# Context attention: the output product of three steps ago issued ahead of the score product

**Trace summary.** How to read it: one execution, slowest core, us unless ns; L and a number is a source line. 1 busy time by engine, 2 the same in 40 slices (tenths; PEclk the granted TensorE clock), 3 DMA queues, 4 the chain that set the end, 5 groups by cost and what they waited for, 6 DMA issues and landing times. The chain is left out here.

```text
span 1688.4 us, 26441 instructions
## 1 busy us (share of the span) xinstructions
PE 1550.2 (92%) x9112; PEld 1391.2 (82%) x9112; DVE 1163.8 (69%) x2820; ACT 850.6 (50%) x1744; POOL 447.5 (27%) x618
## 2 busy tenths in 40 slices
PE   6899999999999999999999999999849888889798
PEld 5799889879889979888988988987737677777597
DVE  5367578568658758887887897876479969536612
ACT  3234743844664573474385376366346522346432
POOL 3241011102102102111110210563037454347352
PEclk9989999999999999999999999999979989899999
DMA  7735121022022121111102212231374162133150
GB/s 232 216 68 159 42 51 48 21 63 58 17 51 54 34 44 50 35 43 45 53 20 61 60 32 50 71 100 33 142 238 141 56 207 84 45 105 107 56 145 20
DMA packets 123820, 133.41 MB, mean 79 GB/s; under 512 B 40562, under 2 KB 101618, under 8 KB 122370
## 3 DMA queue, kind: packets, MB, share of 16 engines
q1 hardware_dynamic: 123538, 131.68, 26.9%
q10 hardware_dynamic: 144, 0.00, 0.0%
HBM read 107.64 MB, written 26.00 MB: 79 GB/s over the span
## 5 line engine op out<-in xcount | busy, mean ns | idle before, releaser
L151 POOL TENSOR_TENSOR keep_c_lo<-keep_raw,keep_c_hi 128x256 fp32r<-128x256 f32 (+1 forms) x192 | 136.9, 744 | 813.6 <-ACT keep_c_hi L831 541.8
L1029 DVE TENSOR_TENSOR a_p_lo<-a_ps,a_p_hi 128x400 fp32r<-128x400 f32 (+1 forms) x416 | 235.7, 570 | 130.0 <-ACT a_p_hi L845 125.4
L914 DVE TENSOR_REDUCE a_max<-a_ps 100x2 f32<-100x512 f32 (+1 forms) x448 | 259.0, 613 | 30.4 <-PE a_ps L1157 25.2
L845 ACT ACTIVATE a_p_hi<-a_ps 128x400 fp32r<-128x400 f32 (+1 forms) x416 | 209.7, 504 | 53.8 <-PE a_ps L32 14.0
L841 ACT ACTIVATE a_ps<-a_ps 128x400 f32<-128x400 f32 (+1 forms) x416 | 203.2, 488 | 41.9 <-PE a_ps L32 41.4
L795 ACT ACTIVATE a_k_hi<-a_ps 96x256 fp32r<-96x256 f32 (+3 forms) x288 | 109.5, 380 | 166.0 <-PE a_ps L32 162.4
L1157 PE MATMUL a_ps<-a_k_hi,a_q_hi 96*100 96x256 f32 (+1 forms) x768 | 167.3, 287 | 10.6 <-DVE a_max L914 6.8
L30 PE MATMUL a_ps<-keep_c_hi,keep_wkv 128*128 128x256 f32 (+1 forms) x576 | 167.8, 291 | 9.3 <-PEq L311 9.1
L905 DVE TENSOR_TENSOR a_k_lo<-a_ps,a_k_hi 96x256 fp32r<-96x256 f32 (+3 forms) x288 | 121.5, 422 | 71.8 <-ACT a_k_hi L795 65.9
L795 ACT ACTIVATE a_v_hi<-a_ps 128x384 fp32r<-128x384 f32 (+1 forms) x104 | 51.0, 491 | 225.9 <-PE a_ps L32 225.9
L31 PE MATMUL a_ps<-keep_c_lo,keep_wkv 128*128 128x256 f32 (+1 forms) x576 | 163.2, 283 | 0.0
(11 more groups left out here) (287 smaller groups left out, 3617.1 us busy)
## 6 DMA issues: line engine op xcount, KB each, us to landing
keep_raw<-in_ctxT SPq DMA_DIRECT2D x40, 512.0 KB, 4.1
t_feats<-in_ctxT SPq DMA_DIRECT2D x16, 1024.0 KB, 6.2
t_feats<-in_ctxT SPq DMA_DIRECT2D x8, 840.0 KB, 5.9
t_feats<-in_wgT SPq DMA_DIRECT2D x20, 256.0 KB, 3.6
t_feats<-in_wuT SPq DMA_DIRECT2D x20, 256.0 KB, 4.1
t_feats<-in_wdT SPq DMA_DIRECT2D x20, 256.0 KB, 4.5
a_scale<-recip_scratch SPq DMA_DIRECT2D x32, 150.0 KB, 2.7
q_hi_scratch<-q_q_hi SPq DMA_DIRECT2D x24, 150.0 KB, 2.0
```

The source lines that it names most:

```text
L151: last = nc.gpsimd.tensor_tensor(keep["c_lo"][:, slot, k, 0:n], keep["raw"][:, k, 0:n], keep["c_hi"][:, slot, k, 0:n].bitcast(F32), ALU.su ...
L845: nc.scalar.activation(p_hi[0:n, g % RING, :], bank, ACT.Copy).then_inc(p_hi_ready, 1)
L914: nc.vector.tensor_reduce(maxima[:, heads[0]:heads[-1] + 1, c], ps[0:T, S0 + n % 3, 0:len(heads) * CHUNKS[c][1]].rearrange("p (h k) -> p h ...
L1029: nc.vector.tensor_tensor(p_lo[0:n, s % RING, :], ps[0:n, S0 + s % S_BANKS, 0:G * T], p_hi[0:n, s % RING, :].bitcast(F32), ALU.subtract).t ...
```

**Old kernel.**

- median of 3 runs: 1696.79 us (1690.42 to 1697.45)
- profiled execution, time: 1690.17 us
- profiled execution, span: 1688.4 us
- TensorE (PE) matmul busy: 1550.2 us, 92% of the span
- VectorE (DVE) busy: 1163.8 us, 69%
- ScalarE (ACT) busy: 850.6 us, 50%
- GpSimd (POOL) busy: 447.5 us, 27%
- mean granted TensorE clock: 0.974

**Reference program.**

```python
hidden = jnp.concatenate([context, latents], axis=1)
q = (latents @ Wq.T).reshape(b, q_len, H, HD)
k = (hidden @ Wk.T).reshape(b, s_len, KV, HD)
v = (hidden @ Wv.T).reshape(b, s_len, KV, HD)
...
scores = jnp.einsum('bkgqd,bksd->bkgqs', q, k) * scale
attn = jax.nn.softmax(scores.astype(jnp.float32), axis=-1).astype(q.dtype)
out = jnp.einsum('bkgqs,bksd->bkgqd', attn, v)
...
return out @ Wo.T
```

**Patch.** In each score step from the fourth on, the three matmuls of the output product of step s-3 are issued ahead of the three of the score product of step s, where they were issued behind them. The number of matmuls, the buffers and every wait stay the same. The first three steps of a batch have no output product, and the last three output products of a batch are issued in the next batch's first projection group (after the loop for the last batch), as before.

```diff
                     for s in range(STEPS):
-                        score(b, s)
                         if s >= LAG:
                             weigh_values(b, s - LAG)
+                        score(b, s)
                         if s in OUT_STEPS:
                             project_out(b, OUT_STEPS[s])
```

**Estimate beforehand.** TensorE was taken to bound the score steps, at 1.10 us each. Normalisations 9 us, third projections 4.4, batch starts 4.4 and another 7 made about 25 us of loss: 1721 us, 8 times in 10 between 1702 and 1745.

**Outcome.** The edit cost 1.0% of the run time.

The changed kernel took 1713.18 us (median of 4 runs, 1708.97 to 1714.16), against 1696.25 us before (median of 4). The ratio is 1.0102, with a 95% interval of 1.0077 to 1.0126: about 17 us slower. The profiled execution took 1708.97 us with a span of 1707.2 us; the granted clock was 0.975, against 0.974.

A forecast was written before the change was run, and what follows sets the result against it.

The forecast's parts named there:

- The steady step: Undisturbed score steps: pitch stays 1.10 us, with about 0.3 to 0.4 us of slack left before the output product.
- The start of a batch: First output product of each batch: one product less covers the first latency, 0.55 us a batch, 4.4 us in all.
- The normalisations: VectorE held 1.32 us, next low part about 0.9 us late: stall about 0.55 us, two in each of 8 batches, 9 us.
- The third output projection: Waits for the third normalisation; comes one product earlier relative to its operands: 0.55 us in each batch, 4.4 us.
- The lump of 7 us: Three batches with a busier VectorE, late scale factors and ScalarE's extra copies in the last batch: another 7 us together.
- The strongest way to the other side: ScalarE's earlier copy keeps VectorE ahead of its extra work, stalls vanish, idle times shrink: 1692 us; within 0.5% got 0.13.

**Why the prediction was right, and where its sum was off.**

The forecast was a slower kernel, 1721 us within 1702 to 1745; it took 1713.18 us, a ratio of 1.0102 (1.0077 to 1.0126) to the kernel before. The mechanism was as forecast, and the errors in the sizes of its terms partly cancelled.

**The main cause.** The new order puts each output product 5 products behind the score product that feeds it, where it stood 7 behind. The way through ScalarE and VectorE takes 2.37 us and did not get much shorter, so the time to spare before the output product fell from 1.39 us to 0.36 us, and VectorE's other work, which the old order hid, now stalls TensorE, the engine that sets the pace. That this is the cause is shown from three sides. With the new order, the output product taken from four steps ago and four buffers for the high and low parts, the kernel took 1690.32 us, the same as the kernel before beside it (ratio 1.0003); with the four buffers alone it took 1713.41 us, ratio 1.0135. With the old order and the output product of two steps ago it took 1705.65 us, ratio 1.009. And with the longest piece of VectorE's other work, the normalisation of a head's output, split over two steps, about 9.5 of the 17 us came back (1699.85 us, ratio 1.0046).

**The steady step was right.** The prediction had the undisturbed step unchanged at 1.10 us with 0.3 to 0.4 us of slack; the trace shows 1.10 us and 0.36 us.

**The start of a batch was right.** It forecast 0.55 us per batch, because one product less covers the first latency. The first output product starts 1.34 us after the score product ahead of it, where it was 0.80 us: 0.54 us more, 4.3 us in 8 batches.

**The normalisations were nearly right in the quiet batches.** It forecast a stall of 0.55 us for each of the first two normalisations of a batch, 9 us in all; the step took 0.47 us more in the batches without other VectorE work and without late scale factors.

**The third output projection was sized too high.** It forecast 0.55 us in each batch, 4.4 us; the idle time ahead of these matmuls rose from 5.5 to 7.8 us, 2.3 us. In batches 4, 6 and 7 it rose from 0.26 to 0.28 us to 0.72 us, nearly as forecast; in batches 1 to 3, where it had been 0.96 to 1.11 us, it did not rise (0.80 to 1.00 us).

**The lump of 7 us was a guess over terms with different signs.** It stood for three batches with a busier VectorE, late scale factors, and extra copies of ScalarE in the last batch, which were not measured apart. In batches 4 to 6, where VectorE has two small operations in every step, the step of a normalisation took about 0.9 us more instead of 0.47 (at the first of the two, 0.3 us of it before already), and five other steps took another 0.15 to 0.5 us each.

In batch 1 the scale factors of a normalisation, which come by a DMA, were late in both kernels: VectorE waited 1.77 us for them before and 1.96 us after. With less slack TensorE stood idle 2.28 us for the low part behind it instead of 1.09. Then the granted clock of TensorE fell to the lower of its two levels, 1.2 instead of 2.4 GHz, which it did not do there in the kernel before, and the score product and output projection behind it took about 1.6 us longer. The prediction had no term for the clock.

The last batch gave some of this back, which the prediction did not see either. There VectorE waits for a DMA that stands in the queue behind the store of GpSimd's last results for another stage. Before, this wait was 5.83 us and the steps lost 6.5 us; about 2.2 us of that came after the wait, when the granted clock was 0.50 and the products started 1.00 us apart instead of 0.55. In the changed kernel this DMA was issued 17.55 us later and the score product of that step started 21.55 us later; the wait was 2.05 us, the steps lost 1.5 us, and the clock did not fall. So about 5 us of the delay vanished in a wait that was there already, in the profiled pair. That this wait takes up delays in general was not tried.

In the profiled pair the terms are: start 4.3 us; first and second normalisations with late scale factors, 11.7 us net, 1.6 us of it the lower clock of batch 1; third projection 2.3 us; VectorE's other work in batches 4 to 7, 5.9 us; the last batch's DMA wait and the clock behind it, less by 5.1 us. Together 19.1 us, against 18.8 us between the spans and 16.9 us between the medians. The prediction's sum was about 25 us. Without the last batch's gain the terms come to 24.2 us; that this is so near is partly luck, because the third projection was half as large as forecast and the fall of the clock was not forecast at all.

**The strongest way to the other side did not happen.** It was that ScalarE's earlier copy would keep VectorE ahead. The copy did begin earlier (idle time ahead of it 53.8 us before, 13.3 us after), but the low part comes 2.37 us after the score product's start against 2.46 us before: 0.09 us gained, 1.10 us lost.

The Trainium skill, "Perfetto Trace Analysis", section "Optimization Strategy", says that the same gap repeating on an engine that should be saturated can mean too little buffer space. Here the changed kernel with one more buffer and nothing else did not bear that out: 1713.41 us, ratio 1.0135. The same page, section "Optimizing Scalar/DVE Operations", says that breaking up instructions can help where VectorE is not saturated but causes bubbles on other engines. Here VectorE was 68% busy, and spreading its normalisation over two steps, with no instruction made smaller, gave back about 9.5 us.

**What to carry to other kernels.**

In a software pipeline, count the products between the one that makes an operand and the one that uses it: swapping two products within a step is a change of lag, here from 7 to 5 products. Compare that distance with the latency of the way between plus the longest other operation that any engine on the way runs in one step (here 2.37 us plus about 0.9 us of lateness against 2.75 us). If a product must move earlier, lengthen the lag and the ring of buffers with it (here both from three to four), or cut the longest interruption into pieces that fit the slack, 0.36 us here.

**What was not expected of the hardware.**

A stall behind a pipelined matmul is under-reported as idle time: in the changed kernel an output product that came late at a normalisation (324.26 us) shows 0.24 us of waiting, while the step took 1.58 instead of 1.10 us. In total the waits for low parts and for the third projection rose by 13.5 us, the span by 18.8 us. The Trainium skill, "Perfetto Trace Analysis", section "Identifying the Most-Contended Engine", warns that matmul busy time is not a good measure of how close a kernel is to its limit, because matmuls are pipelined; this trace fits that, since TensorE's busy time rose from 1550.2 to 1556.2 us for the same 9112 matmuls in a slower kernel.

A stall can cost clock as well as time. The stretch behind the 2.28 us of idle time in batch 1 of the changed kernel (us; busy time of PE, PEld, DVE, ACT and POOL; granted clock; DMA share; GB/s):

```profile
343.60:348.60 5.00, 4.97 (x12) 2.87 (x13) 1.51 (x3) 0.99 (x2) 0.00 (x0) 0.66 0.56 88
```

Three matmuls in it:

```profile
344.37 0.54 PE L30 MATMUL a_ps<-a_q_hi,a_k_hi 97*128 97x400 f32 x1
344.70 0.54 PE L31 MATMUL a_ps<-a_q_lo,a_k_hi 97*128 97x400 f32 x1
345.04 0.54 PE L32 MATMUL a_ps<-a_q_hi,a_k_lo 97*128 97x400 f32 x1
```

The stretch behind the 4.14 us of idle time in the last batch of the kernel before:

```profile
1166.88:1171.60 4.72, 4.72 (x14) 3.73 (x15) 4.41 (x10) 1.84 (x4) 0.00 (x0) 0.50 0.10 33
```

In these stretches matmuls start 0.33 us apart, against 0.18 us elsewhere in the score steps. Behind the 1.09 us of idle time in batch 1 of the kernel before, the granted clock stayed at 1.00. The means over the whole span, 0.974 and 0.975, hardly differ: each kernel lost clock in a place where the other kept it.
